# Second hop: all gathers first, then all scatters, with the node blocks beside the scatters

**Profile.** The page is one execution under the profiler, slowest core; times in us unless marked ns, Lnnn a source line. Parts: engine busy times, 40 slices in busy tenths (PEclk is TensorE's granted clock), DMA queues, the critical chain, the costliest instruction groups (busy, mean ns, idle before and its releaser), DMA issues. The chain is left out here.

```text
span 3083.0 us, 24112 instructions
## 1 busy us (share of the span) xinstructions
PE 1612.3 (52%) x6025; PEld 957.5 (31%) x6025; DVE 1791.9 (58%) x2682; ACT 981.8 (32%) x2013; POOL 2216.3 (72%) x2232
## 2 busy tenths in 40 slices
PE   1777777887777777861222222333332233222287
PEld 0444444444444444441212211211111112111155
DVE  3999999999999999973454443111111111111296
ACT  1666666666666666650000000000000000000054
POOL 5677777777777777656777775777777777777642
PEclk9999999999999999999999999655555555555598
DMA  4321111111111111101112111000000000000263
GB/s 140 90 91 50 29 29 21 29 29 29 28 29 29 29 26 24 28 11 14 20 21 21 20 21 18 14 14 14 14 12 13 13 14 14 13 13 13 77 228 125
DMA packets 192161, 113.03 MB, mean 37 GB/s; under 512 B 137787, under 2 KB 169199, under 8 KB 191002
## 3 DMA queue, kind: packets, MB, share of 16 engines
q1 hardware_dynamic: 128274, 91.42, 10.3%
q0 software_dynamic: 63200, 19.82, 5.8%
q10 hardware_dynamic: 552, 0.27, 0.0%
HBM read 71.82 MB, written 39.52 MB: 36 GB/s over the span
## 5 line engine op out<-in xcount | busy, mean ns | idle before, releaser
L952 DVE TENSOR_TENSOR_SCAN h_acc<-h_keep,h_acc,h_pg 16x1024 f32<-16x1024 f32 x49 | 114.3, 2334 | 792.7 <-PE h_pg L926 792.7
L548 PE MATMUL p_hb<-rows,wts 16*128 16x512 f32 x392 | 403.0, 1129 | 266.1 <-ACT rows L468 266.1
L407 POOL DMA_INDIRECT x_all<-in_x,src_t x392 | 377.4, 963 | 138.2 <-issue 129.2
L872 POOL DMA_INDIRECT stage_all<-a_tab,g_all x392 | 372.5, 950 | 136.8 <-issue 119.2
L752 POOL DMA_INDIRECT g_all<-f_tab,src_t x392 | 371.9, 949 | 128.9 <-issue 119.2
L883 POOL DMA_INDIRECT ag_tab<-ag_all,row_t x392 | 378.5, 966 | 119.5 <-issue 119.2
L422 POOL DMA_INDIRECT f_tab<-f_all,row_t x392 | 384.3, 980 | 101.0 <-issue 71.3
L557 PE MATMUL p_wm<-rows,wts 17*128 17x512 f32 x392 | 401.3, 1125 | 8.6 <-DVE e L614 8.6
L553 PE MATMUL p_e<-rows,wts 17*128 17x512 f32 x392 | 402.8, 1129 | 2.2 <-ACT al L484 2.2
L567 PEld LDWEIGHTS p_f<-out_sum,ratio 128*128 128x128 f32 x1568 | 344.1, 332 | 85.0 <-issue 83.9
L567 PE MATMUL p_f<-out_sum,ratio 128*128 128x16 f32 x1568 | 344.7, 370 | 10.1 <-ACT f_all L502 7.3
(11 more groups left out here) (124 smaller groups left out, 3100.6 us busy)
## 6 DMA issues: line engine op xcount, KB each, us to landing
mask_b<-mask_d SPq DMA_DIRECT2D x49, 512.0 KB, 3.8
ag_tab<-zeros SPq DMA_DIRECT2D x8, 1568.0 KB, 8.0
n_t<-ag_tab SPq DMA_DIRECT2D x24, 512.0 KB, 5.4
f_tab<-none_rows SPq DMA_DIRECT2D x8, 833.0 KB, 8.6
n_f<-f_tab SPq DMA_DIRECT2D x24, 272.0 KB, 3.1
x_all<-in_x,src_t POOLq DMA_INDIRECT x392, 2.4
f_tab<-f_all,row_t POOLq DMA_INDIRECT x392, 2.1
g_all<-f_tab,src_t POOLq DMA_INDIRECT x392, 2.4
```

The lines of the kernel that those rows point to most:

```text
L407: pool.indirect_dma_start(x_all[:, k, :], None, x, bass.IndirectOffsetOnAxis(ap=src_t[:, k:k + 1], axis=0)) \
L548: nc.tensor.matmul(p_hb[:, :], wts[H0:SK, cols], rows[H0:SK, i % 2, q, :], start=True, stop=True).then_inc(hb_ready, 1)
L872: pool.indirect_dma_start(stage_all[:, k, F:LK], None, a_tab, bass.IndirectOffsetOnAxis(ap=g_all[:, k, F:XW].bitcast(i32), axis=0)) \
```

**Starting point.**

| | us |
|---|---|
| median of 3 runs | 3083.51 (3077.54 to 3083.7) |
| profiled execution | 3085.07 |
| its span in the profile | 3083.0 |
| POOL (GpSimd) busy | 2216.3, 72% |
| DVE (VectorE) busy | 1791.9, 58% |
| PE (TensorE) busy | 1612.3, 52% |
| ACT (ScalarE) busy | 981.8, 32% |

**Reference program.**

```python
h = relu(layernorm(x))
x = x + edge_softmax_layer(h, edge_attr, src, dst)    # softmax over the edges of one dst
h = relu(layernorm(x))

def sage(x, W_l, b, W_r):                             # twice: 16 -> 32, relu, 32 -> 16
    msg_sum = segment_sum(x[src], dst, N)
    deg = segment_sum(ones(E), dst, N)
    return (msg_sum / maximum(deg, 1)[:, None]) @ W_l + b + x @ W_r

return x + sage(relu(sage(h, W1_l, b1, W1_r)), W2_l, b2, W2_r)
```

**Change tried.** The second hop and the node pass become one block. GpSimd issues all gathers, then all scatters, and adds one to `placed` when a group's scatters have landed, for which it waits in the middle of the next group. The sync engine loads the `ag_tab` rows of node block m when as many groups are in place as the block needs. These numbers (`need`) are counted from `dst` on VectorE in the first hop. The two additions that GpSimd did in the node pass move to VectorE, buffers of the node blocks lie in `x_all`, and TensorE, ScalarE and VectorE take the node blocks behind the last group of the second hop. The layer norm of every stage loses two small VectorE operations: the mean's factor goes into the centring and the variance's into ScalarE's logarithm.

```diff
-    def mean_of(n, rows):
+    def centre(n, rows):
         dve.wait_ge(s["sum"], n)
-        nc.vector.tensor_scalar(nm, sm, -1.0 / F, None, ALU.mult).then_inc(s["mean"], 1)
-
-    def centre(n, rows):
-        dve.wait_ge(s["mean"], n)
-        nc.vector.tensor_tensor(cc, rows, spread(nm, F), ALU.add).then_inc(s["cent"], 1)
+        nc.vector.scalar_tensor_tensor(cc, spread(sm, F), -1.0 / F, rows, ALU.mult, ALU.add).then_inc(s["cent"], 1)
...
-    def variance(n, rows):
-        dve.wait_ge(s["sqsum"], n)
-        nc.vector.tensor_scalar(ve, vs, 1.0 / F, EPS, ALU.mult, ALU.add).then_inc(s["var"], 1)
-    return {"sum": sum_of, "mean": mean_of, "cent": centre, "sq": square, "sqsum": square_sum, "var": variance}
...
-def layernorm_rstd(nc, act, s, n, ve, ln, rs):
-    act.wait_ge(s["var"], n)
-    nc.scalar.activation(ln, ve, ACT.Ln).then_inc(s["ln"], 1)
+def layernorm_rstd(nc, act, s, n, epsc, vs, ln, rs):
+
+    act.wait_ge(s["sqsum"], n)
+    nc.scalar.activation(ln, vs, ACT.Ln, bias=epsc[:, :], scale=1.0 / F).then_inc(s["ln"], 1)
     act.wait_ge(s["ln"], n)
     nc.scalar.activation(rs, ln, ACT.Exp, scale=-0.5).then_inc(s["rstd"], 1)
...
                 for i in range(NI + 1):
                     if i < NI:
                         forth(i)
                     if i >= 1:
                         back(i - 1)
+                    if i == NT + 1:
+                        pe.wait_ge(counted, NT)
+                        pe.sem_inc(gate, 1)
+                        nc.tensor.matmul(p_c, ones_c[:, :], counts[:, :], start=True, stop=True).then_inc(summed, 1)
...
+                def count(b):
+
+                    if b == 0:
+                        dve.wait_ge(d_loaded, 16 * 2)
+                        dve.wait_ge(ends_set, 1)
+                    else:
+                        dve.wait_ge(counted, b)
+                    nc.vector.tensor_tensor(under[:, :], dstn[:, :], until[:, b:b + 1].broadcast_to([NC, CHUNK]), ALU.is_lt).then_inc(under_done, 1)
+                    dve.wait_ge(under_done, b + 1)
+                    nc.vector.tensor_reduce(counts[:, b:b + 1], under[:, :], AX.X, ALU.add).then_inc(counted, 1)
...
+                    if i < NT:
+                        count(i)
+                    if i == NT + 2:
+                        needs()
+
+
+def hop_and_nodes(nc, gate, pool_gate, x, f_tab, a_tab, ag_tab, keep_d, out, ident, epsc, ones3, w1, b1c, w2g, w2n, b2r,
+                  row_t, need, x_all, g_all, stage_all, ag_all, rc_all):
...
+                def load_nodes(m):
+                    k = m % S
+                    if m >= S:
+                        sp.wait_ge(o_part, m - S + 1)
...
+                        sp.dma_start(x_b[:, k, :, :].rearrange("p k f -> p (k f)"), xv[m]).then_inc(x_full[k], 16)
+                        sp.dma_start(f_b[:, k, :, :].rearrange("p k f -> p (k f)"), fv[m]).then_inc(f_full[k], 16)
...
+                def load_edges(m):
+
+                    k = m % S
+                    if m >= S:
+                        sp.wait_ge(n_mean, m - S + 1)
+                        sp.wait_ge(o_done, m - S + 1)
...
+                        sp.wait_ge(placed, sp.value_load(need[0:1, m:m + 1], min_val=1, max_val=NI))
+                        sp.dma_start(t_b[:, k, :, :].rearrange("p k f -> p (k f)"), av[m]).then_inc(t_full[k], 16)
+
+                def store(m):
+                    k = m % S
+                    sp.wait_ge(o_done, m + 1)
...
+                sp.wait_ge(acc_done, NI)
+                for m in range(NT):
+                    if m + S - 1 < NT:
+                        load_nodes(m + S - 1)
+                    load_edges(m)
+                    if m >= 1:
+                        store(m - 1)
+                store(NT - 1)
...
+                def in_place(i):
+                    pool.wait_ge(sent[i % RING], 16 * T * (i // RING + 1))
+                    pool.sem_inc(placed, 1)
+
                 def scatter(i):
                     pool.wait_ge(mean_done, i + 1)
-                    if i >= RING:
-                        pool.wait_ge(sent[i % RING], 16 * T * (i // RING))
                     pool.sem_inc(pool_gate, 1)
                     for t in range(T):
                         k = i * T + t
                         pool.indirect_dma_start(ag_tab, bass.IndirectOffsetOnAxis(ap=row_t[:, k:k + 1], axis=0), ag_all[:, k, :], None) \
                             .then_inc(sent[i % RING], 16)
-
-                for i in range(NI + 2):
-                    if i < NI:
-                        gather(i)
-                    if i >= 2:
-                        scatter(i - 2)
-                for k in range(RING):
-                    pool.wait_ge(sent[k], 16 * T * ((NI + RING - 1 - k) // RING))
+                        if t == T // 2 and i > 0:
+                            in_place(i - 1)
+
+                for i in range(NI):
+                    gather(i)
+                for i in range(NI):
+                    scatter(i)
+                in_place(NI - 1)
...
+                layernorm_rstd(nc, act, ls, 1, epsc, vs[:, :], lnv[:, :], rs[:, :])
+                for m in range(NT):
+                    mean_in(m)
+                    rows_out(m)
+                    if m + 1 < NT:
+                        layernorm_rstd(nc, act, ls, m + 2, epsc, vs[:, :], lnv[:, :], rs[:, :])
+                    relu(m)
...
+                def turn(m):
+                    if m == 0:
+                        pe.wait_ge(acc_done, NI)
+                    pe.wait_ge(ls["h"], m + 1)
+                    pe.wait_ge(n_mean, m + 1)
+                    if m > 0:
+                        pe.wait_ge(n_rows_done, m)
+                    pe.sem_inc(gate, 1)
+                    for t in range(KG):
+                        last = nc.tensor.transpose(n_pt[:, t * P:(t + 1) * P], stage[:, m % S, t * G:(t + 1) * G, :].rearrange("p g k -> p (g k)"), ident[:, :])
+                    last.then_inc(n_turned, 1)
+
+                def hidden(m):
+                    if m == 0:
+                        pe.wait_ge(hid_done, NI)
+                    pe.wait_ge(n_rows_done, m + 1)
+                    if m > 0:
+                        pe.wait_ge(n_hid_done, parts * m)
+                    pe.sem_inc(gate, 1)
+                    for cols in part_cols:
+                        nc.tensor.matmul(n_ph[:, cols], w1[:, :], n_rows[:, cols], start=True, stop=True).then_inc(n_hid_ready, 1)
+
+                def finish(m):
+                    if m == 0:
+                        pe.wait_ge(mean_done, NI)
+                    else:
+                        pe.wait_ge(o_part, m)
+                    pe.wait_ge(n_hid_done, parts * (m + 1))
+                    pe.sem_inc(gate, 1)
+                    nc.tensor.matmul(p_o[:, :], ones3[:, :], b2r[:, :], start=True, stop=False)
+                    for t in range(KG):
+                        last = nc.tensor.matmul(p_o[:, t * G * F:(t + 1) * G * F], n_hid[:, t * P:(t + 1) * P], w2n[:, :], start=False, stop=(t == KG - 1))
+                    last.then_inc(o_ready, 1)
+
+                for m in range(NT):
+                    turn(m)
+                    hidden(m)
+                    finish(m)
...
+                def normed(m):
+                    k = m % S
+                    dve.wait_ge(x_full[k], 16 * (m // S + 1))
+                    dve.wait_ge(f_full[k], 16 * (m // S + 1))
+                    if m >= S:
+                        dve.wait_ge(n_turned, m + 1 - S)
+                    nc.vector.tensor_tensor(x_b[:, k, :, :], x_b[:, k, :, :], f_b[:, k, :, 0:F], ALU.add).then_inc(x1_done, 1)
+                    dve.wait_ge(x1_done, m + 1)
+                    if m > 0:
+                        dve.wait_ge(ls["h"], m)
+                    layernorm_stats(nc, dve, ls, m + 1, x_b[:, k, :, :], sm[:, :], cc[:, :, :], sq[:, :, :], vs[:, :])
+                    layernorm_out(nc, dve, ls, m + 1, stage[:, k, :, 0:F], cc[:, :, :], rs[:, :])
+
+                def add(m):
+                    k = m % S
+                    dve.wait_ge(o_ready, m + 1)
+                    dve.wait_ge(t_full[k], 16 * (m // S + 1))
+                    if m >= S:
+                        dve.wait_ge(stored[k], 16 * (m // S))
+                    nc.vector.tensor_tensor(o_b[:, k, :, :], p_o[:, :].rearrange("p (k f) -> p k f", f=F), x_b[:, k, :, :], ALU.add).then_inc(o_part, 1)
+                    dve.wait_ge(o_part, m + 1)
+                    nc.vector.tensor_tensor(o_b[:, k, :, :], o_b[:, k, :, :], t_b[:, k, :, F:LK], ALU.add).then_inc(o_done, 1)
+
+                normed(0)
+                for m in range(NT):
+                    if m + 1 < NT:
+                        normed(m + 1)
+                    add(m)
...
```

More of the change, by code:

```diff
@@ L82, in gnn_program @@
         b1c = sb("b1c", [P, 1])
+        epsc = sb("epsc", [P, 1])
         w2g = sb("w2g", [P, G, F])
@@ L90, in gnn_program @@
         setup(nc, m_loaded, src, dst, keep_d, mask_d, a_tab, w_msg, b_msg, w_attn, b_attn, w1l, b1, w1r, w2l, b2, w2r,
```

(198 more changed lines are left out.)

201 lines of the change are left out of this document (3 added, 198 removed).

**Outcome.** Run time went down by 4.5%.

The changed kernel takes 2944.03 us (median of 4 runs, 2940.82 to 2946.24) against 3083.61 us (4 runs beside it): a ratio of 0.9552, 95% interval 0.9539 to 0.9564, 140 us faster. The profiled execution took 2943.35 us, its span is 2940.8 us.

What follows compares the result with a forecast made beforehand. GpSimd's queue of indirect transfers was taken to set the pace after the edge stage, which VectorE bounds. 3083.5 - 120 (node pass) - 45 (layer norm) - 8 (reordering) = 2910 us, range 2870 to 2960.

Steps and rivals of the forecast that it cites:

- the node blocks run beside the second hop's scatters: Node pass: 25 blocks run beside the scatters, about 20 us each, instead of all after the hop; saves 120 us.
- 45 us from the shorter layer norm in the edge stage: Edge stage on VectorE: operations of 1.11 and 0.14 us go, 49 times, 61 us busy time; 45 us counted as saved.
- GpSimd's load, feared as the next limit: Edge stage: GpSimd, nearly full itself, becomes the next limit, so 45 of 61 us are counted.
- 63 us forecast: Behind the last scatter: two blocks, a store and 15 to 20 us of lag remain, about 63 us.
- 15 to 20 us of lag: Node blocks, nearly in series at just the scatters' pace, fall behind the scatters by 15 to 20 us.
- 8 us of waits: Second hop: reordering alone wins only the few waits between gathers and scatters, some 8 us.
- The feared loss: Second hop: node traffic delays scatter landings, GpSimd loses over 4 us in each of 49 groups, 3106 us; slower 0.02.

**Why the prediction was right in direction and 34 us too low.**

**Main cause, as forecast: the node blocks run beside the second hop's scatters.** The time from the last scatter to the end fell from 182.6 to 35.8 us, by 146.7 us, which is more than the 142.2 us that the profiled span lost in all. With the changed kernel but every block held back until all scatters were in place, the time rose to 3349.4 us; with the order of gathers and scatters alone changed in the kernel before, it stayed at 3080.0 us against 3083.5. Neither the order nor the other edits bring this gain; the overlap does.

**The step that failed: 45 us from the shorter layer norm in the edge stage.** The change removes two small operations of VectorE, one of 1.11 us that scales the mean and one of 0.14 us. The prediction took them out of VectorE's time in each of the edge softmax's 49 groups and gave back a share. This stage became only 3.8 us shorter. The step took the wait to be removed with the operation. It was a wait for GpSimd's product (`ratio`, 128x512, 1.27 us) at that point of VectorE's order, and the change puts the centring, which subtracts the mean, just there: its mean time rose from 0.26 to 1.20 us, and 43 of the 49 end with a product, as 43 of the 49 small operations did before. With the centring alone moved back to its old place, two scans of VectorE later, it took 0.27 us, the first hop started 37 us earlier, and the kernel took 2908.7 us. Against the kernel before, the edge stage was then 1402.07 - 1361.23 = 40.8 us shorter: most of the 45 us were to be had, and GpSimd's load, feared as the next limit, took at most the other 4. The edit that lost 37 us of them is that of the order list, whose entry `("sum", "mean", "cent")` becomes `("sum", "cent", None)`; it had to be read with the timeline beside it.

The Trainium skill, "SBUF — State Buffer", section "Who interferes with whom", states the rule: VectorE and GpSimd share a pair of SBUF ports as an exclusive lock, so that an operation of VectorE with two SBUF inputs contends with a GpSimd instruction that reads SBUF, and one that runs in a two-port mode, which `tensor_scalar` can enter, contends with GpSimd. The traces agree: the mean's `TENSOR_SCALAR` (1.11 us) and the centring with two SBUF inputs (1.20 us) both end with the product, while the scans and products of VectorE in the same stage, which take one input from PSUM, keep their 1.25 to 1.27 and 0.67 to 0.69 us beside it. In which mode the `TENSOR_SCALAR` ran, no run here shows.

**The time behind the last scatter was sized too long: 63 us forecast, 35.8 measured.** The forecast counted two blocks, a store and 15 to 20 us of lag. It took 21 us for a block, from load to sum, from the old node pass's first one, against 20 us of scatters per block, and let the lag build up. In the new order a block took 15.6 us from load to sum (2616.97 to 2632.58), and one followed the other every 18.0 us when all were held back until the end (449 us for 25). So the blocks waited for the scatters, 99 us in 16 waits, and no lag was left. They kept that pace although TensorE was granted 0.53 to 0.59 of full speed there (stretches of 90 to 100 us), near the lower of its two levels, 1.2 and 2.4 GHz. The last two blocks also overlapped, 16.8 and 9.6 us. This gave 27 us more than forecast.

**Small terms went the other way.** The second hop was to lose 8 us of waits. With the order alone changed it did lose 5.8 us, but beside the node blocks a scatter took 984 ns, against 957 with the order alone changed and 959 with the blocks held back, 10 us in 392, and the hop ended 4.7 us longer than before. The first hop grew by 3.6 us: its gathers took 959 ns instead of 949. VectorE counts the edges per block from 1415 to 1664 us; up to then the gathers took 970 ns, and 946 in the rest of the hop, while in the kernel before they took 949 in both parts. That the counting causes this fits, but was not tried.

In sum the forecast was -120 - 45 - 8 = -173 us, and the traces show -146.7 - 3.8 + 4.7 + 3.6 = -142.2 us. That the total came out near is in part luck: 58 us forecast too much in the edge stage and the two hops stand against 27 us too little behind the last scatter. The 2908.7 us of the kernel with its centring moved back meet the forecast of 2910 in the same way, with 23 us too much against 27 too little. The feared loss, scatters held up by the wait in the middle of each group, did not come: GpSimd waited 1.5 us in all for earlier scatters to land.

**What to carry to other kernels.**

A stage that only waits for an indirect queue to end can be cut into blocks that start when their own rows are in place; ask then whether one block's serial time fits the queue's pace (18.0 us in 20.45 here), since its own speed alone no longer counts. An operation that takes far longer than its size says may be paying for its place in the order, as here (1.20 us against 0.27): look at what the other engine does at that moment, and where the change puts the next operation, before you book its time as saved.

**What the runs showed that was not expected.**

The wait passed from one operation to another of a different kind and sixteen times the size: the mean's operation took 1.11 us in its place, the centring 1.20 us in the same place. And scatters issued by GpSimd slow down beside the node blocks: 984 ns on average against 957 to 959 ns without, single ones up to 1390 ns. All 49 scatters above 1.0 us overlap in time an operation of VectorE that reads two inputs from SBUF, while the 292 that overlap none took 0.95 to 0.99 us; no run changed those operations alone, so that they are the cause is not shown.
